# Retention in a decoder layer: one float32 matmul in place of three bf16 ones, on row strips and 32-column tiles

**Profiler page.** How to read it: one execution, slowest core, us unless ns; L and a number is a source line. 1 busy time by engine, 2 the same in 40 slices (tenths; PEclk the granted TensorE clock), 3 DMA queues, 4 the chain that set the end, 5 groups by cost and what they waited for, 6 DMA issues and landing times.

```text
span 359.1 us, 7944 instructions
## 1 busy us (share of the span) xinstructions
PE 276.5 (77%) x3122; PEld 215.6 (60%) x3129; DVE 234.7 (65%) x666; ACT 133.8 (37%) x273; POOL 137.2 (38%) x171
## 2 busy tenths in 40 slices
PE   0699899998984888989999988676799997980000
PEld 0367779998974556655878854444577775760000
DVE  2799949797997677697687578778635331120594
ACT  1678373333422276626554440000223322210445
POOL 7055141667357310000022210002778778665250
PEclk9999589896989799999999879998599999695555
DMA  8400000000004700000010331000001010200303
GB/s 237 192 0 4 2 2 4 5 4 3 4 2 150 319 2 1 1 2 0 0 41 22 91 87 7 2 1 2 17 6 22 6 14 1 21 0 0 117 0 117
DMA packets 17556, 13.50 MB, mean 38 GB/s; under 512 B 5776, under 2 KB 16656, under 8 KB 17136
## 3 DMA queue, kind: packets, MB, share of 16 engines
q1 hardware_dynamic: 13808, 12.30, 10.5%
q0 software_dynamic: 3712, 0.70, 1.9%
HBM read 10.48 MB, written 4.52 MB: 42 GB/s over the span
## 4 chain that ended last, share of the span: by engine, by line
PE 21%; DVE 16%; issue 8%; POOL 8%; DMA 4%; ACT 4%; POOLq 0%; ACTq 0%; DVEq 0%
POOL acc_dram L590 4%; POOL QT L579 4%; PE ring L617 3%; PE ring L833 3%; PE ring L819 2%; DMA acc_dram<-PB,idx 2%; DVE stats L1385 2%; PE ring L882 2%; DVE P L1559 1%; PE ring L927 1%; PE ybank L833 1%; DVE VZB L1598 1%; ACT KD L1172 1%; PE ybank L936 1%; DVE KD L1663 1%
## 5 line engine op out<-in xcount | busy, mean ns | idle before, releaser
L590 POOL DMA_INDIRECT acc_dram<-PB,idx x24 | 37.0, 1541 | 13.2 <-issue 6.9
L579 POOL DMA_INDIRECT QT<-rows_dram,idx x24 | 24.6, 1027 | 43.7 <-DVE idx L1610 37.0
L701 PE MATMUL ybank<-PB,VZB 128*128 128x64 bf16 x768 | 33.8, 207 | 3.0 <-DVE PB L1269 3.0
L701 PEld LDWEIGHTS ybank<-PB,VZB 128*128 128x128 bf16 x768 | 33.1, 110 | 3.9 <-DVE PB L1269 3.3
L1087 ACT CAST PB<-P 128x512 bf16<-128x512 f32 x32 | 19.8, 618 | 30.4 <-DVE P L1336 30.4
L513 POOL TENSOR_TENSOR SM<-SR,C 128x128 f32<-128x128 f32 x28 | 14.8, 530 | 36.9 <-DVE SR L1355 18.4
L560 POOL TENSOR_TENSOR GT<-QD,mv 128x512 f32<-128x512 f32 x3 | 3.1, 1042 | 62.7 <-DVE mv L1388 62.7
L1165 ACT ACTIVATE M<-ring,VC 128x320 f32<-128x320 f32 x11 | 5.8, 527 | 54.1 <-PE ring L927 54.1
L668 PE MATMUL ring<-QT,BIG 32*128 32x64 bf16 x768 | 23.6, 194 | 1.8 <-DVE P L1336 1.3
L1623 DVE TENSOR_SCALAR PB<-ring,QT 128x128 f32<-128x128 f32 (+1 forms) x17 | 5.9, 349 | 28.8 <-PE ring L938 28.8
L1336 DVE TENSOR_TENSOR P<-ring,M 128x512 f32<-128x512 f32 x32 | 21.8, 683 | 4.5 <-PE ring L668 4.5
(11 more groups left out here) (280 smaller groups left out, 701.5 us busy)
## 6 DMA issues: line engine op xcount, KB each, us to landing
BIG<-ew_dram SPq DMA_DIRECT2D x2, 2048.0 KB, 10.2
W<-w_dram SPq DMA_DIRECT2D x1, 1124.0 KB, 8.7
X<-x_dram SPq DMA_DIRECT2D x4, 256.0 KB, 6.1
KD<-acc_dram SPq DMA_DIRECT2D x4, 256.0 KB, 3.7
out_dram<-HT SPq DMA_DIRECT2D x4, 256.0 KB, 2.3
rows_dram<-GT SPq DMA_DIRECT2D x3, 256.0 KB, 2.4
acc_dram<-GT SPq DMA_DIRECT2D x3, 256.0 KB, 2.8
VC<-vec_dram SPq DMA_DIRECT2D x1, 656.0 KB, 9.6
```

Source lines behind the costliest of these rows:

```text
L579: nc.gpsimd.indirect_dma_start(out=XE[0:CH[c], e % XS, c, :], out_offset=None, in_=rows, in_offset=bass.IndirectOffsetOnAxis(ap=idx[0:CH[c ...
L590: nc.gpsimd.indirect_dma_start(out=acc, out_offset=bass.IndirectOffsetOnAxis(ap=idx[0:CH[c], e, c:c + 1], axis=0), in_=YE[0:CH[c], 3 * (e ...
L701: last = nc.tensor.matmul(y, VS[:, u % 2, i, wv, r, :], PP[:, wp, HG * (u % 2) + g, at:at + CS], start=(c % TC == 0 and r == wv == wp == 0 ...
```

**Old kernel.**

| | before |
|---|---|
| time, median of 3 runs | 358.59 us |
| profiled execution | 360.88 us, span 359.1 us |
| mean granted TensorE clock | 0.874 |
| TensorE matmuls busy | 276.5 us (77%), 3122 |
| VectorE busy | 234.7 us (65%), 666 instructions |
| ScalarE busy | 133.8 us (37%), 273 instructions |
| GpSimd busy | 137.2 us (38%), 171 instructions |

**Computes.**

```python
q = (h @ Wq.T).reshape(Bx, Tx, H, d)
k = (h @ Wk.T).reshape(Bx, Tx, H, d)
v = (h @ Wv.T).reshape(Bx, Tx, H, d)
g = jax.nn.sigmoid(h @ Wg.T)
gam = jax.nn.sigmoid(gamma)
def step(S, qkv_t):                       # scanned over the tokens
    q_t, k_t, v_t = qkv_t
    S = gamma[None, :, None, None] * S + k_t[..., :, None] * v_t[..., None, :]
    o_t = jnp.einsum('bhd,bhde->bhe', q_t, S)
    return (S, o_t)
y = _group_norm(y, gn_w, gn_b).reshape(Bx, Tx, Dx)
y = g * y
x = x + y @ Wo.T
```

**Modification.** Queries, keys, values and masked scores stay in float32, and the instructions that made high and low parts are gone. Each trio of matmuls becomes one float32 matmul. In the scores, two head groups are interleaved, so that consecutive matmuls use different strips of 32 rows. The products with the values load 32 columns of weights in place of 128 and write one strip of 32 output rows; consecutive ones use different column tiles. The spread values fill a quarter of the space they filled before; only that quarter is zeroed, and four copies a unit spread them in place of eight.

```diff
@@ -136,7 +136,7 @@
         job(("hT", b), "hT_ready", b + 1)
     for b in range(NB):
         job(("q", b), "qd_ready", b + 1)
-        job(("k", b), "klo_ready", b + 1)
+        job(("k", b), "k_ready", b + 1)
         if b + 2 < NB:
             job(("hT", b + 2), "hT_ready", b + 3)
         job(("kt", b), "kd_ready", b + 1)
@@ -321,15 +321,10 @@
 
 
         H2P = HT[:].bitcast(BF16).rearrange("p (b w n) -> p b w n", b=NB, w=2)
-        QP = QT[:].bitcast(BF16).rearrange("p (w n) -> p w n", w=2)
-        KE = BIG[:].bitcast(BF16).rearrange(
-            "p (w c j s) -> p w c j s", w=2, j=HJ, s=CS)
-        KP = YG[:].rearrange("p s c -> p (s c)").bitcast(BF16).rearrange("p (s w n) -> p s w n", s=2, w=2)
-        VP = Hb[:].rearrange("p t d -> p (t d)").bitcast(BF16).rearrange("p (w t d) -> p w t d", w=2, d=D)
-        PP = PB[:].rearrange("p s c -> p (s c)").bitcast(BF16).rearrange("p (w s c) -> p w s c", w=2, c=512)
-
-        VS = VZB.rearrange(
-            "p (u i w r d) -> p u i w r d", u=2, i=SC, w=2, r=NPAIR)
+        KE = BIG[:].rearrange("p (c j s) -> p c j s", j=HJ, s=CS)
+        KS = YG
+
+        VS = VZ[:, 0, :].rearrange("p (u h k r d) -> p u h k r d", u=2, h=2, k=SC // 2, r=NPAIR)
         R = QD[:].rearrange("p (t d) -> p t d", d=D)
         X2 = KD
         H2 = KD
@@ -423,11 +418,10 @@
         AM = KD
         FIN = HT[:].rearrange("p (t d) -> p t d", d=D)
 
-        def strips(u, half, part, head):
-
-            base = VS[CS * head:CS * head + CS, u % 2, half, part, 0, DH * head:DH * head + DH]
-            chunk = SC // 2 * 2 * NPAIR * D
-            return bass.AP(base.tensor, base.offset, [list(base.ap[0]), [chunk, SC // 2], [D + 2 * DH, NPAIR],
+        def strips(u, half, head):
+
+            base = VS[CS * head:CS * head + CS, u % 2, half, 0, 0, DH * head:DH * head + DH]
+            return bass.AP(base.tensor, base.offset, [list(base.ap[0]), [2 * 32, SC // 2 * HG], [32 + 2 * DH, 2],
                                                       [1, DH]])
 
         def unit(k):
@@ -484,23 +478,22 @@
 
         @block.gpsimd
         def _(pool):
-            nc.gpsimd.memset(VZ, 0.0).then_inc(sem("vz_zero"), 1)
+            nc.gpsimd.memset(VZ[:, 0, :], 0.0).then_inc(sem("vz_zero"), 1)
             pool.wait_ge(sem("vz_zero"), 1)
 
             def spread_v(u):
 
-                pool.wait_ge(sem("vlo_ready"), u // SB + 1)
+                pool.wait_ge(sem("v_ready"), u // SB + 1)
                 if u >= 2:
                     pool.wait_ge(sem("av_done"), SC * (u - 1))
-                    pool.wait_ge(sem("vz_ready"), 8 * (u - 1))
-                for part in range(2):
-                    for half in range(2):
-                        for head in range(2):
-                            src = VP[CS * half:CS * half + CS, part, 2 * u:2 * u + 2, :].rearrange(
-                                "p t (r a e) -> p t r a e", a=2, e=DH)[:, :, :, head, :]
-                            nc.gpsimd.tensor_copy(strips(u, half, part, head), src).then_inc(sem("vz_ready"), 1)
-
-                            pool.wait_ge(sem("vz_ready"), 8 * u + 4 * part + 2 * half + head + 1)
+                    pool.wait_ge(sem("vz_ready"), 4 * (u - 1))
+                for half in range(2):
+                    for head in range(2):
+                        src = V[CS * half:CS * half + CS, 2 * u:2 * u + 2, :].rearrange(
+                            "p t (g r a e) -> p (t g) r a e", g=HG, a=2, e=DH)[:, :, :, head, :]
+                        nc.gpsimd.tensor_copy(strips(u, half, head), src).then_inc(sem("vz_ready"), 1)
+
+                        pool.wait_ge(sem("vz_ready"), 4 * u + 2 * half + head + 1)
 
             def mask_state(c):
 
@@ -513,18 +506,8 @@
                 nc.gpsimd.tensor_tensor(SM[:, c % 4, :], SR[:, n % 4, :], const("blockdiag"), ALU.mult).then_inc(
                     sem("state_ready"), 1)
 
-            def v_rest(b):
-
-                pool.wait_ge(sem("vhi_ready"), b + 1)
-                pool.wait_ge(sem("v_ready"), b + 1)
-                nc.gpsimd.tensor_tensor(VP[:, 1, tiles(b), :], V[:, tiles(b), :], VP[:, 0, tiles(b), :],
-                                        ALU.subtract).then_inc(sem("vlo_ready"), 1)
-
-            v_rest(0)
             spread_v(0)
             spread_v(1)
-            for b in range(1, NB):
-                v_rest(b)
             for u in range(NS):
                 for c in range(SC * u, SC * u + SC):
                     if c % TC < TC - 1:
@@ -657,19 +640,20 @@
                 pe.wait_ge(sem("kexp_ready"), u // SB + 1)
                 pe.wait_ge(sem("kexp_act"), u // SB + 1)
                 pe.wait_ge(sem("qd_ready"), u // SB + 1)
-                for g in range(HG):
-                    key = ("s", u, g)
-                    room(pe, key)
-                    rows32 = slice(32 * g, 32 * g + 32)
+                for g0 in range(0, HG, 2):
+                    for g in (g0, g0 + 1):
+                        room(pe, ("s", u, g))
                     for i in range(SC):
                         at = slice(CS * (SC * u + i), CS * (SC * u + i + 1))
                         for r in range(2):
-                            for wk, wq in PARTS:
-                                last = nc.tensor.matmul(bank(key)[:, (2 * i + r) * CS:(2 * i + r + 1) * CS],
-                                                        KE[rows32, wk, SC * u + i, 2 * r:2 * r + 2, :].rearrange(
-                                                            "p j s -> p (j s)"),
-                                                        QP[rows32, wq, at], start=(wk == wq == 0), stop=(wk == 1))
-                    done(key, last)
+                            for g in (g0, g0 + 1):
+                                rows32 = slice(32 * g, 32 * g + 32)
+                                last = nc.tensor.matmul(
+                                    bank(("s", u, g))[:, (2 * i + r) * CS:(2 * i + r + 1) * CS],
+                                    KE[rows32, SC * u + i, 2 * r:2 * r + 2, :].rearrange("p j s -> p (j s)"),
+                                    QT[rows32, at], start=True, stop=True)
+                                if (i, r) == (SC - 1, 1):
+                                    done(("s", u, g), last)
 
             def chunk_states(u):
                 pe.wait_ge(sem("kd_ready"), u // SB + 1)
@@ -691,17 +675,15 @@
                 if c % TC:
                     pe.wait_ge(sem("state_ready"), state_number(c - 1) + 1)
                     nc.tensor.matmul(y, SM[:, (c - 1) % 4, :], QD[:, c * CS:(c + 1) * CS], start=True, stop=False)
-                pe.wait_ge(sem("vz_ready"), 8 * (u + 1))
-                for r in range(NPAIR):
-                    g = r // 2
-                    if i == 0 and r % 2 == 0:
-                        pe.wait_ge(sem("plo_ready"), HG * u + g + 1)
-                    for wv, wp in PARTS:
-                        at = (2 * i + r % 2) * CS
-                        last = nc.tensor.matmul(y, VS[:, u % 2, i, wv, r, :],
-                                                PP[:, wp, HG * (u % 2) + g, at:at + CS],
-                                                start=(c % TC == 0 and r == wv == wp == 0),
-                                                stop=(r == NPAIR - 1 and wv == 1))
+                pe.wait_ge(sem("vz_ready"), 4 * (u + 1))
+                for rr in range(2):
+                    at = (2 * i + rr) * CS
+                    for g in range(HG):
+                        if i == rr == 0:
+                            pe.wait_ge(sem("p_ready"), HG * u + g + 1)
+                        last = nc.tensor.matmul(y[32 * g:32 * g + 32, :], VS[:, u % 2, i % 2, i // 2, 2 * g + rr, :],
+                                                PB[:, HG * (u % 2) + g, at:at + CS],
+                                                start=(c % TC == 0 and rr == 0), stop=(rr == 1))
                 last.then_inc(sem("av_done"), 1)
 
             def group_mean(b):
@@ -1014,25 +996,21 @@
             rms_rstd(3)
             for b in range(NB):
                 filled(act, ("q", b))
-                nc.scalar.copy(QP[:, 0, toks(b)], bank(("q", b))[:]).then_inc(sem("q_ready"), 1)
+                nc.scalar.copy(QT[:, toks(b)], bank(("q", b))[:]).then_inc(sem("q_ready"), 1)
                 filled(act, ("k", b))
                 if b >= 2:
                     act.wait_ge(sem("kexp_ready"), b - 1)
                     act.wait_ge(sem("kexp_act"), b - 1)
-                nc.scalar.copy(KP[:, b % 2, 0, :], bank(("k", b))[:]).then_inc(sem("k_ready"), 1)
+                nc.scalar.copy(KS[:, b % 2, :], bank(("k", b))[:]).then_inc(sem("k_ready"), 1)
                 if b + 2 < NB:
                     h_T(b + 2)
                 filled(act, ("v", b))
-                nc.scalar.copy(VP[:, 0, tiles(b), :], by_tile(bank(("v", b))[:])).then_inc(sem("vhi_ready"), 1)
                 nc.scalar.copy(V[:, tiles(b), :], by_tile(bank(("v", b))[:])).then_inc(sem("v_ready"), 1)
 
```

(47 more changed lines are left out.)

**Outcome.** New time over old: 1.050, so slower.

The changed kernel takes 376.4 us (median of 4 runs, 374.14 to 379.65) where the kernel before takes 359.04 us: a ratio of 1.050, 95% interval 1.040 to 1.061. It is slower, by 17 us. One of the four runs of the kernel before (363.61 us) was in a slower state, and the ratio leaves it out, as all ratios here leave out such runs.

What follows compares the result with a forecast made beforehand. TensorE was taken to set the pace between 32 and 112 us. From 358.6 us it took 10 for cheaper products, 2 at the head and 1 for the clock: 345.6, so 346 us, 80% range 331 to 358.

Steps and rivals of the forecast that it cites:

- the clock term: Retention stage at clock 0.66: if float32 is throttled less than dense bf16, part comes back; 1 us counted.
- The price of a float32 product: Retention products: nearest float32 matmul rows, busy time over count, read as 124 ns and 111 ns each.
- A score was put at 75 ns: Retention scores: 75 ns per float32 product, for 32 rows, half the columns and a neighbour in another strip; trio 92 ns.
- A value product was put at 110 ns: Retention values: 110 ns per float32 product, loading only 32 columns with neighbours on other column tiles; trio 132 ns.
- the 47 us of the prediction: Retention stage: 256 value products at 110 ns plus 256 scores at 75 ns, about 10 us less than before.
- the 57.4 us: Retention stage before: cost of the bf16 products to be replaced, 33.8 us for values plus 23.6 us for scores.
- the relief of VectorE, ScalarE and GpSimd: VectorE loses 21.9 us of low parts, mostly off the path; ScalarE and GpSimd are lightened off the path.
- The head: From 20 to 30 us, VectorE fully busy: low parts and half the spread keys go; only 2 us counted.
- The overlap: Retention: if strips and column tiles run side by side, products fall to some 30 us, time about 331 us.
- The strongest other way: Retention: no tile overlap, full loads at 124 ns or more, 63.5 us of products, 362.5 us; chance of slower 0.11.

**Why the prediction was wrong.**

The prediction was faster, 346 us within 331 to 358; measured were 376.4 us. The direction was wrong, and the time is outside the range. The step that failed is the clock term: the prediction let the float32 products run at a slightly better clock than the bf16 ones, and they ran at half clock for 50 us in a row, where the kernel before had only passing dips.

**The main cause is the clock.** In the changed kernel TensorE is busy in all of its windows from 70 to 120 us with the clock granted at 0.50. One unit of retention (four chunks of 64 tokens; there are eight) takes 12.22 us, against 7.17 before at full clock. With four float32 products of 128 by 512 put ahead of every unit, which kept the clock near full, the rest of the same unit took 6.88 us. The whole stage, from 31.37 to 128.99 us there, took 128.99 - 31.37 - 31.9 = 65.7 us less the 31.9 us of added work, where it took 95.9 us in the changed kernel and 79.8 us in the kernel before. The change does make less work for TensorE; from 70 us on it runs at half the pace. The 65.7 us are no measure of what the change saves, as the kernel before was itself at half clock for part of its 79.8 us.

**The clock term had the wrong sign.** The prediction supposed that float32 may be throttled less than dense bf16 and counted 1 us back. It had no row for this, and the stage grew by 16.1 us. The product with the carried state, which was not touched, went from 13.9 to 18.6 us, and the scores from the 27.2 us that they take at a nearly full clock to 40.3. What brings the clock back in the kernel before is the bf16 value products over all 128 columns: put back alone, with float32 scores kept, they gave a clock of 0.83 and 1.00 in windows where the changed kernel had 0.50, and the scores took 3.40 us a unit again. That kernel took 366.35 us, not clear of the kernel before (ratio 1.013, 0.996 to 1.030); its scores are dearer. With the column tiles alone, in bf16, the clock was 0.50 from 70 to 110 us and the time was 364.39 us although the value products had fallen from 33.8 to 15.2 us. With float32 values over the whole width the clock was 0.50 from 40 to 60 us and again from 95 to 180 us, and the one run took 435.79 us.

**The price of a float32 product was misread by two.** The prediction divided a row's busy time by its count, 124 ns and 111 ns, and took each entry for one product; each product is two entries, as the chunk states show (28 in the source, 56 in the row). A float32 value product over the whole width measured 224 ns at full clock. The two estimates made from it missed in opposite ways:

- A score was put at 75 ns and costs 3.33 us / 32 = 104 ns at full clock. In bf16 the trio cost 2.61 / 32 = 82 ns. So scores became dearer, by 0.73 us a unit, 5.8 us in all, where the prediction had them cheaper.
- A value product was put at 110 ns and costs 0.37 us / 8 = 46 ns at full clock, since four column tiles do run side by side. Its bf16 trio cost 0.70 / 8 = 88 ns at full clock.

Together they are 256 x 104 + 256 x 46 = 38 us at full clock, under the 47 us of the prediction, so that the two misses partly cancelled by luck. But the 57.4 us that it set them against were taken at a mix of clocks: at full clock the bf16 trios are 256 x 82 + 256 x 88 = 44 us, and 5 us were there to gain, not 10. Part of that is lost elsewhere: the product with the state took 0.27 us of the pace of a chunk ahead of whole-width bf16 values and takes 0.36 ahead of the tiles. At full clock a unit gains 7.17 - 6.88 = 0.29 us, an estimated 2.3 us over eight units.

**What held.** TensorE did set the pace: in the changed kernel it is busy for all of each window from 20 to 120 us. In the kernel before it had still waited for VectorE, 3.0 us ahead of value products and 1.8 us ahead of scores; these waits went to 0.0, which the prediction did not count. Otherwise the relief of VectorE, ScalarE and GpSimd (27.6, 23.8 and 24.7 us less busy) did not reach the end. The head gave 1.0 us, where 2 were counted: the first score starts at 30.97 us in place of 31.95. The overlap is real: with the score strips run one after the other the kernel took 423.91 us in place of 376.4, though alternating strips also alternates PSUM banks, and which of the two it needs was not tested.

**The strongest other way** was named as tiles without overlap and a full load for each product, 362.5 us. The side was right and the mechanism was not: the overlap was there.

**What stays open.** What it is in these products that leaves the clock low was not isolated. Recorded pauses are not needed, for TensorE was busy in 10.00 of 10 us both at 0.50 and, with the bf16 values, at 1.00; but the ends of matmuls are modelled in the profile, so short gaps inside a stream are not ruled out. It is not small coverage of the array alone, for with float32 values on all rows and columns the clock was at 0.50 too. Six wide bf16 products a unit, two at a time, did not keep the clock up (0.50 from 80 to 110 us, 399.34 us); four long float32 ones in a row brought it back, and the gate projection, eight recorded matmuls of 512 columns, had done so once in the changed kernel itself (the products ahead of it at half clock, the scores behind it at their full-clock 3.40 us). Data may also matter: the first were made of a constant table that is mostly zeros, the second of weights. This was not separated.

The Trainium skill (TensorE: Matmul & The Clock Gate, "What's actually happening") has a clock gate with two levels, 1.2 and 2.4 GHz, which is opened by recent work of TensorE and closes after idling. The traces show the two levels and that wide work opens it. In the kernel before, three of the four falls within retention came with a wait of TensorE of 1.34, 1.05 and 1.76 us, which fits; the fourth, near 64 us, came with none. The changed kernel does not fit: it fell and stayed at 0.50 with no idle time in the record, and the measurement decides. The same page of the Trainium skill ("Weight-path perf modes") says that the fast weight load applies to 128 weights that are not float32. The traces agree: in the kernel before, 768 whole-width bf16 loads were busy for 33.1 us, 43 ns each, and with float32 values over the whole width 512 loads were busy for 92.9 us, 181 ns each, both at a mix of clocks.

**What to carry to other kernels.**

Before a stage is moved from dense bf16 products to small tiles or float32, look at what restores TensorE's clock in it: a cheaper product can save nothing if it took the place of the one that brought the clock back, as here where value products at less than half the price (15.2 us for 33.8) gave no time back. Count products in the source against the count in the row before dividing, since each float32 product stands as two. Where a stage is at half clock with no pause, put a dense stretch in as a test: if the same lines take half as long behind it, the clock is the cause.

**What the runs showed of the hardware that was not expected.**

- TensorE at half clock while never idle: 10.00 of 10 us busy, 0.50, for 50 us in a row.
- 31.9 us of added dense work made the kernel only 7 to 8 us longer, since it brought the clock back.
- Interleaving two strips of 32 rows (and two PSUM banks) nearly halves a float32 score, from 11.46 / 32 = 0.36 us to 6.23 / 32 = 0.19 us at half clock, weight loads included.
- Four column tiles made a chunk of 24 bf16 products take 0.29 us net at full clock in place of 0.70, and 0.44 at half clock. The same chunk as 8 float32 products took 0.37 and 0.59.
